# The first layer's norm work handed from VectorE to GpSimd

## The edit

In the first attention the relative sum, the inner centring, gamma, beta, the residual sum and the outer centring are issued by GpSimd. VectorE keeps the moments of both norms and waits for GpSimd's relative sum, its residual sum and its outer centring. Other layers are as before. The lines that declare the two semaphores are left out.

```diff
@@ -708,6 +710,43 @@
                         ins = g.tensor_scalar(z, z, 1.0, floor_[:, m % 4, i, t:t + 1], ALU.min, ALU.max)
                     ins.then_inc(s_half_clip, 1)
 
+            def add_relative(b):
+
+                pool.wait_ge(s_norm, quad0["L0a"] + 4 * (b + 1))
+                if b == 0:
+                    pool.wait_ge(s_side_done, moved[("L0a", ("relout", 1, 1))])
+                    pool.wait_ge(s_load["vec"], 32)
+                for t in range(T):
+                    o = o_sb[:, b % 2, P * t:P * t + P].rearrange("p (h d) -> p h d", d=8)
+                    ins = g.tensor_tensor(o, o, rel_out[:, t, :, b, :], ALU.add)
+                ins.then_inc(s_rel_added, 1)
+
+            def scale_rows(b):
+
+                done = lambda n: pool.wait_ge(s_scaled_rows, 3 * b + n)
+                pool.wait_ge(s_rstd, powers[0])
+                for t in range(T):
+                    ins = g.tensor_scalar(o_res[:, t, :], o_sb[:, b % 2, P * t:P * t + P], mv[:, t, 0:1], rstd[:, t:t + 1],
+                                          ALU.subtract, ALU.mult)
+                ins.then_inc(s_scaled_rows, 1)
+                done(1)
+                over_t = lambda name: wide_of(name).unsqueeze(1).broadcast_to([P, T, D])
+                g.tensor_tensor(o_res[:, :, :], o_res[:, :, :], over_t("gamma"), ALU.mult).then_inc(s_scaled_rows, 1)
+                done(2)
+                g.tensor_tensor(o_res[:, :, :], o_res[:, :, :], over_t("beta"), ALU.add).then_inc(s_scaled_rows, 1)
+                done(3)
+                xt = x[:, T * b:T * b + T, :]
+                g.tensor_tensor(xt, xt, o_res[:, :, :], ALU.add).then_inc(s_xadd, 1)
+
+            def center_rows(b):
+
+                pool.wait_ge(s_rstd, powers[0])
+                pool.wait_ge(s_side_full, tail_order[B + b - 1] + 1)
+                for t in range(T):
+                    ins = g.tensor_scalar(xn[:, t, :], x[:, T * b + t, :], mv[:, t, 0:1], rstd[:, t:t + 1],
+                                          ALU.subtract, ALU.mult)
+                ins.then_inc(s_xn, 1)
+
             def split_biases(k):
 
                 c, i = k // 5, k % 5
@@ -828,10 +867,16 @@
                             if layer == "L0a":
                                 widen_values(b)
                             mask_queries(layer, b)
-                        if layer == "L0a" and at == 3 and 0 <= b - 2 < B:
-                            inverse_root()
+                        if layer == "L0a" and 0 <= b - 2 < B:
+                            if at == 1:
+                                add_relative(b - 2)
+                            if at == 3:
+                                inverse_root()
+                                scale_rows(b - 2)
                         if at == 6 and 0 <= b - 2 < B:
                             inverse_root()
+                            if layer == "L0a":
+                                center_rows(b - 2)
                 elif layer == "L1f":
                     for b in range(B):
                         for e in range(8):
@@ -1752,6 +1797,9 @@
                 return ins
 
             def variance(eps):
+                if normed[0] == 2 * B:
+
+                    dve.wait_ge(s_xn, normed[0])
                 for t in range(T):
                     ins = v.bn_aggr(mv[:, t, :], stats[:, t, :])
                 link(ins)
@@ -1772,9 +1820,11 @@
                 return x[:, T * b:T * b + T, :]
 
             def tail_sum(layer, b):
-                if layer != "L0a":
-
-                    dve.wait_ge(s_side_done, moved[(layer, ("hout" if layer == "L1a" else "wo", b))])
+                if layer == "L0a":
+
+                    dve.wait_ge(s_xadd, res_no[(layer, b)] + 1)
+                    return
+                dve.wait_ge(s_side_done, moved[(layer, ("hout" if layer == "L1a" else "wo", b))])
                 ins = tt(tiles(b), tiles(b), o_res[:, :, :], ALU.add)
                 ins.then_inc(s_xadd, 1)
                 dve.wait_ge(s_xadd, res_no[(layer, b)] + 1)
@@ -1794,6 +1844,9 @@
                 moments(tiles(b), LN_EPS)
 
             def tail_center(layer, b):
+                if layer == "L0a":
+                    normed[0] += 1
+                    return
                 if normed[0]:
 
                     dve.wait_ge(s_side_full, tail_order[normed[0] - 1] + 1)
@@ -2200,7 +2253,10 @@
                     o = psO[0][:, 256:512].rearrange("p (t h c) -> p t h c", t=T, h=4)
                     rec = rrec[:, 0:8].rearrange("p (t h) -> p t h", t=T)
                     dve.wait_ge(s_quad_back, Q + 1)
-                    if r == 0 and b >= 2 and layer != "L0a":
+                    if r == 0 and b >= 2 and layer == "L0a":
+
+                        dve.wait_ge(s_xadd, res_no[(layer, b - 2)] + 1)
+                    elif r == 0 and b >= 2:
 
                         dve.wait_ge(s_side_full, order[(layer, ("ot", b - 2, 0))] + 1)
                     link(v.reciprocal(rec, o[:, :, :, 8]))
@@ -2214,21 +2270,12 @@
                             ins = v.copy_predicated(o_sb[:, b % 2, P * t:P * t + P], nanmask[:, :].broadcast_to([P, P]), v_mean(b))
                     ins.then_inc(s_norm, 1)
 
-                def add_relative(b):
-                    dve.wait_ge(s_norm, q0 + 4 * (b + 1))
-                    if b == 0:
-                        dve.wait_ge(s_side_done, moved[(layer, ("relout", 1, 1))])
-                        dve.wait_ge(s_load["vec"], 32)
-                    for t in range(T):
-                        o = o_sb[:, b % 2, P * t:P * t + P].rearrange("p (h d) -> p h d", d=8)
-                        ins = tt(o, o, rel_out[:, t, :, b, :], ALU.add)
-                    link(ins)
+                def result_moments(b):
+                    dve.wait_ge(s_rel_added, b + 1)
+                    if b:
+
+                        dve.wait_ge(s_xn, B + b)
                     moments(o_sb[:, b % 2, 0:256].rearrange("p (t d) -> p t d", t=T), 1e-3)
-
-                def inner_norm(b):
-                    link(center(o_res, o_sb[:, b % 2, 0:256].rearrange("p (t d) -> p t d", t=T)))
-                    link(tt(o_res[:, :, :], o_res[:, :, :], wide_of("gamma").unsqueeze(1).broadcast_to([P, T, D]), ALU.mult))
-                    link(tt(o_res[:, :, :], o_res[:, :, :], wide_of("beta").unsqueeze(1).broadcast_to([P, T, D]), ALU.add))
 
                 for m in range(-2, NH + 12):
                     z = m - LAG
@@ -2241,9 +2288,7 @@
                     b, step = m // HALVES - 1, m % HALVES
                     if 0 <= b < B:
                         if layer == "L0a" and step == 2:
-                            add_relative(b)
-                        if layer == "L0a" and step == 3:
-                            inner_norm(b)
+                            result_moments(b)
                         if step == 4:
                             tail_piece(layer, b, 0)
                         if step == 5:
```

More of the change, by code:

```diff
@@ L471, in build @@
         s_xn = sem("s_xn")
+        s_rel_added = sem("s_rel_added")
+        s_scaled_rows = sem("s_scaled_rows")
         s_hfull = sem("s_hfull")
```

## The program it belongs to

```python
x = x + _L0_attn_ref(_layernorm(x, axis=-1), L0_attn_Wq, ..., L0_attn_gamma, L0_attn_beta)
# inside, 16 heads of width 8:
attn = softmax(einsum('bhqd,bhkd->bhqk', q, k) * scale) + bias[None]   # bias from the relative table
out = einsum('bhqk,bhkd->bhqd', attn, v)                               # back to (b, s, e)
mu = mean(out, axis=-1, keepdims=True)
var = var(out, axis=-1, keepdims=True)
out = (out - mu) / sqrt(var + 0.001) * gamma + beta
# next: x + cross_attention(_layernorm(x), context, ...)
```

## Where the time went without the edit

| | |
|---|---|
| time, median of 3 | 2618.16 us (2617.96 to 2623.47) |
| profiled execution | 2617.18 us, span 2615.4 us |
| busy in the span | PE 85%, DVE 61%, ACT 47%, POOL 30% |
| busy from 120 to 150 us | PE 27.19, DVE 23.38, ACT 21.17, POOL 4.88 us; PE clock 0.94 |
| busy from 150 to 180 us | PE 27.19, DVE 23.62, ACT 20.58, POOL 4.33 us; PE clock 0.94 |
| busy from 270 to 300 us | PE 18.69, DVE 12.51, ACT 6.70, POOL 6.61 us; PE clock 0.64 |
| one reciprocal root on POOL (L665) | 0.70 us |
| PE at L1421 waiting for DVE's o_sb (L2208), 60 to 260 us | 17.0 us in 13 times, longest 1.8 us |

### Profiler output for the unedited kernel

How to read it: one execution, slowest core, us unless ns; L and a number is a source line. 1 busy time by engine, 2 the same in 40 slices (tenths; PEclk the granted TensorE clock), 3 DMA queues, 4 the chain that set the end, 5 groups by cost and what they waited for, 6 DMA issues and landing times. The chain is left out here.

```text
span 2615.4 us, 48588 instructions
## 1 busy us (share of the span) xinstructions
PE 2231.2 (85%) x16173; PEld 1688.4 (65%) x16173; DVE 1589.9 (61%) x4329; ACT 1217.5 (47%) x3526; POOL 792.1 (30%) x1458
## 2 busy tenths in 40 slices
PE   5989799996876898898999799789965999993497
PEld 4666577774654676887777566578844677773264
DVE  3777566565345565676666577578865565664523
ACT  2667465662223564223766577522221555651132
POOL 2111355342651342233010466400000333330154
PEclk9999799998898998999999799889986999996698
DMA  5000000001121000000000000000020000000012
GB/s 177 2 1 1 1 3 6 3 6 67 42 72 55 2 1 1 1 2 29 2 2 2 1 2 2 1 1 1 1 97 0 1 5 4 5 3 5 11 42 78
DMA packets 28312, 48.24 MB, mean 18 GB/s; under 512 B 4786, under 2 KB 21634, under 8 KB 26818
## 3 DMA queue, kind: packets, MB, share of 16 engines
q1 hardware_dynamic: 22948, 34.63, 3.9%
q0 software_dynamic: 5120, 10.50, 1.3%
HBM read 36.72 MB, written 8.42 MB: 17 GB/s over the span
## 5 line engine op out<-in xcount | busy, mean ns | idle before, releaser
L737 POOL TENSOR_SCALAR prob<-prob,share 128x256 f32<-128x256 f32 x640 | 294.0, 478 | 484.3 <-DVE share L2154 484.3
L955 ACT ACTIVATE prob<-psS,peak 128x256 f32<-128x256 f32 x640 | 294.4, 472 | 246.7 <-DVE peak L2130 246.7
L665 POOL TENSOR_TENSOR rstd<-ve,mhalf 128x2 f32<-128x2 f32 x104 | 72.6, 698 | 718.2 <-DVE ve L1761 718.1
L1174 PEld LDWEIGHTS psT<-ident,prob 128*128 128x128 f32 x2048 | 229.5, 145 | 91.0 <-issue 77.5
L1174 PE MATMUL psT<-ident,prob 128*128 128x128 f32 x2048 | 286.9, 285 | 0.6 <-ACT probT L860 0.6
L2130 DVE TENSOR_REDUCE peak<-psS 128x2 f32<-128x512 f32 x320 | 206.1, 686 | 129.6 <-PE psS L1313 129.6
L1313 PE MATMUL psS<-qz 64*128 64x256 f32 x1280 | 181.5, 402 | 8.9 <-ACT prob L955 8.9
L1341 PE MATMUL psO<-probT,kv 128*64 128x256 f32 x1280 | 173.4, 392 | 5.7 <-DVE probT L2161 5.7
L860 ACT ACTIVATE probT<-psT 128x512 f32<-128x512 f32 x256 | 153.4, 599 | 14.4 <-PE psT L1174 13.1
L2161 DVE COPY probT<-psT 128x512 f32<-128x512 f32 x160 | 110.5, 691 | 64.5 <-PE psT L1174 64.5
L860 ACT ACTIVATE kv<-psM 128x128 f32<-128x128 f32 (+2 forms) x128 | 40.3, 315 | 220.2 <-PE psM L1174 191.6
(11 more groups left out here) (441 smaller groups left out, 5475.5 us busy)
## 6 DMA issues: line engine op xcount, KB each, us to landing
wA<-in_L0f_up SPq DMA_DIRECT2D x1, 2048.0 KB, 16.3
wA<-in_L0f_down SPq DMA_DIRECT2D x1, 2048.0 KB, 20.8
wA<-in_L0f_b SPq DMA_DIRECT2D x1, 2048.0 KB, 7.3
wA<-in_L3f_gate SPq DMA_DIRECT2D x1, 2048.0 KB, 7.7
wA<-in_L3f_up SPq DMA_DIRECT2D x1, 2048.0 KB, 12.2
wA<-in_L3f_down SPq DMA_DIRECT2D x1, 2048.0 KB, 16.6
wB<-in_L1f_w SPq DMA_DIRECT2D x3, 512.0 KB, 8.7
wA<-in_L2f_gate SPq DMA_DIRECT2D x1, 1152.0 KB, 4.9
```

What stands on the lines that cost most here:

```text
L665: g.tensor_tensor(rstd[:, :], ve[:, :], mhalf[:, :], ALU.pow).then_inc(s_rstd, 1)
L737: ins = g_.tensor_scalar(z, z, share[:, 2 * (g % 2) + i, t:t + 1], 1.0, ALU.mult, ALU.mult)
L955: ins = a_.activation(prob[:, 2 * (g % 2) + i, 256 * t:256 * t + 256], psS[i][:, 256 * t:256 * t + 256], ACT.Exp, bias=peak[:, i, t:t + 1] ...
L1174: return nc.tensor.transpose(out_, in_, ident[:, :])
```

## Forecast, written ahead of the run

TensorE, busy 27.2 of 30 us in the first layer's loop, was taken as stopped mostly by VectorE. About 10 us gained over 7 batches, less about 1.5 at the layer's end, net 8.5: 2609.5 us, range 2602 to 2618.

## Measured

Change in run time: -0.6%.

The changed kernel takes 2604.06 us (median of 4 runs, 2602.94 to 2607.03) against 2620.02 us for the kernel before beside it (2617.96 to 2623.47). The ratio is 0.994, with a 95% interval of 0.9922 to 0.9957: 16 us faster, or 0.6%. The profiled execution took 2602.94 us, its span is 2601.2 us.

What follows compares the result with a forecast made beforehand.

Steps and rivals of the forecast that it cites:

- one stop per batch and the clock that comes back with it: First layer's loop: VectorE's norm work delays what TensorE's next matmuls need; one such stop is 1.79 us, slower matmuls behind it.
- 1.5 us gained per batch: First layer's loop: the gain counted per batch with the returning clock, over 7 batches about 10 us.
- matmuls of 0.64 instead of 0.41 us behind the stop: First layer's loop: the matmuls right behind the 1.79 us TensorE stop ran slower, 0.64 instead of 0.41 us.
- all 3.2 us of VectorE's work: First layer, per batch: sums, centrings, gamma and beta taken off VectorE, about 3.2 us, not all of it path.
- The end of the layer: First layer's end: TensorE's 8.09 us wait grows by four slower sums and two or three hand-overs, about 1.5 us.
- The three sums: First layer, on GpSimd: one 128x256 sum takes 0.725 us against 0.42; scaling and three sums take 2.8 us.
- The other side: First layer's batches: GpSimd's serial queue makes VectorE wait, eating the gain; 2624 us; slower by over 0.2%: chance 0.08.
- The second wait: First layer, every batch, in the opposing case: VectorE waits about 1 us for GpSimd's residual sum.
- hardly a wait: First layer's loop: GpSimd is done about 155 us, where VectorE wants the residual at 156.3.
- The first wait: First layer, every batch, in the opposing case: VectorE waits about 1 us for GpSimd's relative sum.

## Review

### Why the prediction was right, and where its sizes were off

The main cause: in the kernel before, VectorE ran inner centring, gamma and beta as one 1.5 us chain right ahead of a copy and a division that TensorE's next product waits for. TensorE stopped for it seven times, six times for 1.79 us and once for 1.70, and behind all but the first of these stops the granted clock fell (0.66 in the mean of the 5 us after one of them). Taking the chain out of that place is the whole gain, to what these runs can tell. With that chain alone moved to GpSimd the kernel took 2598.9 us against 2620.2; with gamma and beta left on VectorE but placed one half-step later, 2602.5; with everything moved but that chain, no gain was left (ratio 1.0011, 0.9999 to 1.0023).

- The forecast was 2609.5 us, faster, by one stop per batch and the clock that comes back with it. The direction and the mechanism were right; the time came to 2604.06. The gain is 16.0 us where 8.5 was forecast. That it lies no further off is in part luck: the first layer alone gave 19.15 us, and 3 to 5 of them were lost in later layers.
- The term that was too small: 1.5 us gained per batch, the clock included. Measured, the batches gave 21.1 us in seven, 3.0 each. Of the 27.31 us of a batch, 1.59 were the clock (the first batch, before any fall, took 25.72), and 1.63 more went with the stop (24.09). Four unused matmuls in the place of the stop, with VectorE unchanged, held the clock, took 11.7 us off the seven batches and brought the kernel to 2610.9 us; so the clock's share is some 9 to 12 us. The prediction saw matmuls of 0.64 instead of 0.41 us behind the stop, and did not count the eight turns after them, 1.82 us instead of 1.09, as clock too.
- The same size from the other side: the prediction counted all 3.2 us of VectorE's work as candidates and discounted the sum. The place decides, not the sum. Relative sum, residual sum and outer centring, 1.7 us of work, bring 0.08 us per batch when they are moved as well (24.17 to 24.09).
- The end of the layer was put at 1.5 us more. TensorE's wait there grew by 2.85, from 8.09 to 10.94 us. The term left out is GpSimd's centring, which the forecast, by its numbers, counted at VectorE's time: two tiles took 1.57 us instead of 0.60 in the inner norm, and 1.57 instead of 1.24 in the outer one, together 1.3 us. The three sums cost 0.72 against 0.42, as forecast.
- The other side was that VectorE would wait about 1 us in every batch each for GpSimd's relative and residual sum, which would eat the gain. The second wait is there, 6 times and 6.0 us in all between 60 and 260 us, where the forecast's own sum had "hardly a wait": it gave the scaling and three sums 2.8 us on GpSimd, and they took 4.0 (147.03 to 151.03). But the wait costs nothing that shows: the kernel that moves only the inner norm doesn't have it and its batch is no shorter. The first wait shows only in the last batch, 0.98 us.
- Not in the sum: of the 19.15 us by which the next layer starts earlier, the medians keep 16.0. In the later layers, whose code is the same, TensorE took 6.4 us longer for the same matmuls in the profiled execution; why stays open.

Moving less would have been better: the inner norm alone was 5.2 us faster than the whole change, 2598.9 against 2604.1 us. One reason is seen: the other sums bring nothing in the loop and lengthen the end of the layer on the slower engine, by 0.7 us from the last moments to TensorE (9.46 against 8.78). The rest isn't explained. In the profiled executions 1.7 us of the difference were there before the first changed instruction, where the clock happened to be higher.

### What to carry to other kernels

When a busy engine feeds the bottleneck, look for the longest run of its work that stands ahead of something the bottleneck waits for, and try another place in the same queue before another engine: here placing two instructions per batch one half-step later brought 17.6 us, moving six steps of the work to another engine brought 16.0. Price a stop of TensorE with the matmuls behind it, compared with the same matmuls elsewhere; a stop of 1.79 us and its clock cost 3.2 us here. What moves to a slower engine should be priced once more at the end of the stage, where nothing hides it.

### What the runs showed of the hardware

In a loop in which TensorE was busy 27.2 of 30 us, its granted clock fell to half behind five of six stops of 1.79 us, and extra matmuls whose result nobody reads held it at 1.00 and made the kernel 9.3 us faster. It is no rule for one stop: the first of the six had no fall behind it, and neither had single stops of 2.09 and 2.10 us in two of the other kernels, while one of 2.10 us in the changed kernel had (0.50 from 251 to 254 us). The Trainium skill, TensorE: Matmul & The Clock Gate, section "What's actually happening", says that the clock gate is set by how busy TensorE has recently been; the trace agrees, 0.66 behind the stop and 1.00 with the stop filled. With the chain back on VectorE, the clock stayed at 0.50 twice for 16 us (183 to 199 and 241 to 257 us) although TensorE was busy all of that time.

On GpSimd, a TENSOR_SCALAR of 128x128 whose two operands are columns of values, one for each row, took 0.79 us, against 0.34 on VectorE and against 0.48 on GpSimd for a tile twice as wide with one such column and a constant. The Trainium skill, GPSIMD Engine Reference, section "4.1 Engine selection", calls one-input operations roughly line-rate there and two-input ones about twice as slow; the sums agree in kind (0.73 against 0.42 us, 1.7 times), the centring does not (2.3 times). The measurement decides.
